# Delta levels: a filler projection in two halves around the second products, and two taps moved with it

**Profile.** One profiled execution on the slowest core, in us unless ns is written; L12 is line 12 of the kernel. 1 busy time (PEld: TensorE's weight loads), 2 busy tenths in 40 slices (PEclk: granted clock), 3 DMA queues, 4 the chain that ended last, 5 costly groups with the idle time before them and its releaser, 6 DMA issues. The chain is left out here.

```text
span 763.5 us, 16513 instructions; the slowest of 8 cores (750.7 to 763.5 us)
## 1 busy us (share of the span) xinstructions
PE 668.1 (88%) x6804; PEld 508.8 (67%) x6804; DVE 446.3 (58%) x951; ACT 320.9 (42%) x715; POOL 185.8 (24%) x189
## 2 busy tenths in 40 slices
PE   2968988889898888989999589999999998878998
PEld 1747777677876678768887355656665697645675
DVE  1669876887759768583454476666566234452111
ACT  2753561246431463301332276666556412452221
POOL 1004005510244003441324023333323100431121
PEclk9989999999999998987899699999999999799999
DMA  6060030302003020643400650000000079201700
GB/s 206 10 216 8 3 113 1 114 2 94 21 1 113 3 86 1 175 119 99 143 2 1 200 173 1 1 1 1 1 1 2 1 242 337 107 1 37 274 0 8
DMA packets 11162, 55.71 MB, mean 73 GB/s; under 512 B 2576, under 2 KB 4240, under 8 KB 6864
## 3 DMA queue, kind: packets, MB, share of 16 engines
q1 hardware_dynamic: 10944, 54.39, 22.2%
q10 hardware_dynamic: 144, 0.26, 0.1%
HBM read 54.46 MB, written 0.13 MB: 72 GB/s over the span
## 5 line engine op out<-in xcount | busy, mean ns | idle before, releaser
L1159 DVE SCALAR_TENSOR_TENSOR dn_ct<-dn_raw,dn_cw,dn_ct 128x256 f32<-128x256 f32 x192 | 88.6, 528 | 1.9 <-ACT dn_ct L988 1.7
L1645 POOL TENSOR_SCALAR mla_prob<-mla_prob,mla_rec 128x1601 f32<-128x1601 f32 x32 | 51.4, 1605 | 120.5 <-DVE mla_rec L1717 120.5
L709 PE MATMUL bank<-xnT,dn_w 128*128 128x256 f32 x256 | 66.2, 413 | 7.2 <-DMA dn_w<-in_dn_w 4.4
L1693 DVE TENSOR_REDUCE mla_nh<-bank 128x1 f32<-128x800 f32 x64 | 60.6, 987 | 11.5 <-PE bank L1575 11.2
L709 PEld LDWEIGHTS bank<-xnT,dn_w 128*128 128x128 f32 x256 | 51.1, 206 | 16.9 <-DMA dn_w<-in_dn_w 4.6
L1575 PE MATMUL bank<-mla_rot,mla_q 64*128 64x400 f32 (+1 forms) x256 | 56.4, 548 | 2.3 <-DVE mla_q L1563 1.6
L977 ACT ACTIVATE dn_raw<-bank 128x512 f32<-128x512 f32 x32 | 18.8, 595 | 83.8 <-PE bank L709 67.4
L1669 ACT ACTIVATE mla_prob<-bank,mla_nm 128x800 f32<-128x800 f32 x32 | 29.7, 930 | 56.8 <-DVE mla_nm L1696 56.8
L1609 PE MATMUL bank<-mla_PT,mla_kv 128*64 128x256 f32 (+1 forms) x416 | 51.1, 386 | 2.0 <-ACT mla_cT L1657 2.0
L1591 PE MATMUL bank<-ident,mla_prob 128*128 128x128 f32 x384 | 48.0, 273 | 2.2 <-DVE mla_PT L1706 2.2
L1591 PEld LDWEIGHTS bank<-ident,mla_prob 128*128 128x128 f32 x384 | 44.3, 144 | 3.5 <-DVE mla_PT L1706 3.2
(11 more groups left out here) (278 smaller groups left out, 1387.8 us busy)
## 6 DMA issues: line engine op xcount, KB each, us to landing
moe_ring<-in_m_w SPq DMA_DIRECT2D x16, 1152.0 KB, 15.9
dn_w<-in_dn_w SPq DMA_DIRECT2D x4, 2048.0 KB, 10.1
dn_wz<-in_dn_wz SPq DMA_DIRECT2D x4, 1024.0 KB, 10.2
dn_wo<-in_dn_wo SPq DMA_DIRECT2D x4, 1024.0 KB, 8.6
fold_square<-in_mla_square SPq DMA_DIRECT2D x4, 768.0 KB, 6.8
fold_wide<-in_mla_wide SPq DMA_DIRECT2D x4, 640.0 KB, 4.9
fold_low<-in_mla_low SPq DMA_DIRECT2D x1, 1536.0 KB, 8.9
ffn_gate<-in_f_gate SPq DMA_DIRECT2D x1, 1024.0 KB, 6.4
```

The lines of the kernel that those rows point to most:

```text
L709: last = nc.tensor.matmul(m.bank[:, bank, SEQ * a:SEQ * a + SEQ], w[:, k, 2 * hf + a, HW * ch:HW * ch + HW], m.xnT[:, k, :], start=(k == 0 ...
L1159: t.scalar_tensor_tensor(out=ct[s][:, ch, j], in0=raw[:, ch, j, i:i + SEQ], scalar=cw[s][:, j, ch, i:i + 1], in1=ct[s][:, ch, j], op0=ALU. ...
L1645: self.nc.gpsimd.tensor_scalar(self.prob[:, u % 2, :], self.prob[:, u % 2, :], self.rec[:, u % 2:u % 2 + 1], 1.0, ALU.mult, ALU.mult).then ...
L1693: nc.vector.tensor_reduce(self.nh[:, u % 2, half:half + 1], m.bank[:, 2 * half:2 * half + 2, 0:width], mybir.AxisListType.XY, ALU.max, neg ...
```

**Timings so far.**

- time, median of 3 (lowest to highest): 770.39 us (768.46 to 782.34)
- the profiled execution's own time: 765.28 us
- its span, slowest core: 763.5 us
- TensorE busy: 668.1 us, 88%
- VectorE busy: 446.3 us, 58%
- ScalarE busy: 320.9 us, 42%
- GpSimd busy: 185.8 us, 24%
- mean granted TensorE clock, that core: 0.949

**Reference program.**

```python
x = x + _L0_attn_ref(_layernorm(x), W_qkvz, W_ba, conv_w, ...)   # the part that is changed
...
qkvz = hidden_states @ W_qkvz                       # "projections"
conv = sum(conv_w[:, j] * xp[:, j:j + T, :] for j in range(K_CONV))   # "taps", K_CONV = 4
mixed = silu(conv)
...
M = where(strict, bc[..., :, None] * exp(diff) * einsum('nbhtd,nbhsd->nbhts', kc, kc), 0.0)
A = where(incl, scale * exp(diff) * einsum('nbhtd,nbhsd->nbhts', qc, kc), 0.0)
Tinv = solve_triangular(I + M, I, lower=True)       # "levels"
u0 = einsum('nbhts,nbhsd->nbhtd', Tinv, bc[..., None] * vc)
...
xg = o * silu(z)                                    # z is a projection too ("gates")
```

**Modification.** Each level's filler is computed in two parts: its first half (accumulated columns 0 to 255 of the bank) between the first and the second products, its second half behind the second products, where the whole was. The semaphore that tells ScalarE of the filler is raised behind the second half. In the last round `FILL[l]` goes in front and `("pad", l)` stays behind. In the list of jobs filler and pad move ahead of the `x` jobs. VectorE's four taps per level are split likewise: two between masking and subtraction, two behind.

```diff
     for l in range(1, TOP):
-        LEVEL_JOBS += two("t1", l) + two("x", l) + [FILL[l], ("pad", l)] + two("y", l)
+        LEVEL_JOBS += two("t1", l) + [FILL[l], ("pad", l)] + two("x", l) + two("y", l)
...
-                def gate_job(e, s, job):
+                def gate_job(e, s, job, halves=range(C)):
...
-                    bank = take(job, e, e - 1)
-                    for c in range(C):
+                    bank = take(job, e, e - 1) if halves[0] == 0 else bank_of(job)
+                    for c in halves:
...
-                    last.then_inc(pj.sem, 1)
+                    if halves[-1] == C - 1:
+                        last.then_inc(pj.sem, 1)
...
-                def project(e, jobs):
+                def project(e, jobs, halves=range(2)):
...
-                        bank = take(job, e, e - 1)
+                        bank = take(job, e, e - 1) if halves[0] == 0 else bank_of(job)
...
-                        for a in range(2):
+                        for a in halves:
...
-                        last.then_inc(pj.sem, 1)
+                        if halves[-1] == 1:
+                            last.then_inc(pj.sem, 1)
...
+                    def filler(l, side):
+                        if last_round(e):
+                            ahead((FILL[l], ("pad", l))[side])
+                        elif FILL[l][0] == "p":
+                            project(e + 1, [FILL[l]], [side])
+                        else:
+                            gate_job(e + 1, 1 - s, FILL[l], [side])
...
                             t1_products(l, c)
+                        filler(l, 0)
                         for c in range(C):
                             pe.wait_ge(vm.sem, vm.after(e, ("t1", l, c)))
                             pe.wait_ge(am.sem, am.after(e, ("y", l - 1, c)))
                             x_products(l, c)
-                        ahead(FILL[l])
-                        if last_round(e):
-                            ahead(("pad", l))
+                        filler(l, 1)
                         for c in range(C):
                             pe.wait_ge(vm.sem, vm.after(e, ("x", l, c)))
                             turns(l, c)
...
+                        ahead(2 * l + 2)
                         for c in range(C):
                             if l == 1:
                                 dve.wait_ge(gm.sem, gm.after(e, ("xi", c)))
                             x = X[:, c].rearrange("p m t n -> p t m n")
                             t.tensor_tensor(x, x, pair_of(("x", l, c)), ALU.subtract).then_inc(vm.sem, 1)
-                        ahead(2 * l + 2, 2 * l + 3)
+                        ahead(2 * l + 3)
```

**Effect.** Run time went up by 2.8%.

The changed kernel takes 793.31 us (median of 6, 786.80 to 833.87) against 771.25 us of the kernel before beside it: ratio 1.0279, 95% interval 1.0218 to 1.0341. I had forecast 770.5 us and no difference. It is slower by about 21 us.

The account below looks back on a forecast made before the run. TensorE was taken to bound the kernel where the change acts. Levels two to five +1.6 us, first levels -1.4 and last round +1 gave net about +1 us against 770: predicted 770.5 us, range 765 to 776.

Parts of the forecast that it names:

- a wait for a bank: Second tile's transposes wait until ScalarE has copied the level's own filler out: a new 0.49 us in every level.
- the whole wait ahead of the second products: Second products start 0.34 us late for VectorE's masking; half the filler, about 0.96 us, covers this wait.
- that term: Levels two to five of the first three rounds: +0.13 us each, twelve times, +1.6 us.
- half a filler taken from 2.22 us: First level of a round: half the filler, about 0.96 us, leaves about 1.1 of the 2.2 us wait.
- Priced at 1 us: Last round: VectorE's late copy of the pad's fold holds the same bank pair, +1 us, an estimate.
- The first levels: First level of each of the first three rounds: -0.96 + 0.49 = -0.5 us, three times, -1.4 us.
- The taps: VectorE's split fits: two of four taps (1.67 us) end when the first X subtraction becomes possible.
- The rival that it named: New wait lowers the granted clock in every level: 1.3 us in 20 levels, 796 us; slower by over 2%: 0.04.

**Why the prediction was wrong.**

The cause of the slower time is one line: filler and pad moved ahead of the x jobs (the second products) in the list that hands out the PSUM banks. With this line alone in the kernel before, everything else as it was, the time rose from 769.13 to 793.29 us (ratio 1.0345, 1.0284 to 1.0405), all of the change's loss and more. With all of the change but this line it was 771.51 us (1.0037). The prediction saw this line and found one of its costs, a wait for a bank. The step that failed is its sum: it priced the line by that wait alone, about 1 us net, and had nothing in it for TensorE's instruction fetch falling behind a weight load. The line does three things.

**It splits the transposes. Found, and priced too low.** The prediction saw that the second tile's transposes would wait for ScalarE's copy of the same level's filler, and put 0.49 us on it. With this line alone an undisturbed level went from 5.33 to 5.94 us: 0.61 us. The bank comes free when I said, 0.86 us after the first tile's transposes start (forecast 0.85), but without the wait the second tile's would have started after 0.30 us, not 0.36, and behind it they take 0.05 us more. Halving the filler gives back 0.38 (5.94 to 5.56 us), the whole wait ahead of the second products. So a level costs 0.23 us net where I had 0.13; over the twelve levels two to five of three rounds that term is 2.8 us instead of 1.6. (Two slips in the prediction weigh nothing: it took 0.36 us for a wait that its row shows as 0.34, and half a filler taken from 2.22 us leaves 1.26, not 1.1.)

**It lets a weight load get ahead of TensorE's instruction fetch. Missed altogether, and the largest part.** In the fifth level of rounds one and two TensorE stopped for 3.2 to 5.4 us in the middle of the second products, on every core, and then ran about 5 us at half clock (granted clock 0.50, the 1.2 GHz level). These levels grew from 6.7 and 5.4 us to 11.0 and 11.7. Holding the load back behind the level chain took the changed kernel from 1.0279 to 1.0095 of before, some 14 us, while it gave the kernel before only 0.0046; so the load is the cause of the stop. SyncE issues it, 2 MB of projection weights, when the fourth level's filler ends, and its first packet goes out 0.9 to 2.5 us later. TensorE's next 16 KB of instructions are fetched at nearly the same moment. With the load held back, so that nothing disturbs it, the fetch's packet starts as follows, counted from the fifth level's first transpose: with the old list 1.0 to 1.6 us behind it in round one and 0.8 to 1.0 us ahead of it in round two, with the changed kernel 1.7 to 2.2 us behind it in both. With the load in its place the packet of the changed kernel starts 2.9 to 5.5 us later than that, 3.7 to 6.0 us after the load's first packet and behind 79 to 105 of its 128 packets, where the kernel before has at most 13 ahead; the products resume about 2.4 us after it has started (99.12 to 101.53, 193.82 to 196.17 on one core). What decides the race is not shown. It isn't just whose first packet goes first: in four of sixteen cases the load's first packet came later than the undisturbed fetch would have, and the fetch was behind all the same. Nor is it shown what moves the fetch: the bank wait explains 0.6 us of it, and it moved by about 0.8 us in round one and 2.7 us in round two.

**It keeps the last round at half clock. Priced at 1 us, measured at 7.** The last round's chain took 49.2 us instead of 42.3 as a mean of eight cores (the medians are 47.4 and 42.4; one core took 56.6). Here is its third level in the changed kernel, core 5 (timeline of TensorE, then a window over it, and a window over the same level of the kernel before, core 0; the granted clock is the third column from the end):

```profile
365.56 0.69 PE L805 MATMUL bank<-ident,dn_xT 64*128 64x64 f32 x8 [0.66 <-DVE fold_f1B L1476]
366.18 1.98 PE L816 MATMUL bank<-dn_xT,dn_MT 64*64 64x64 f32 x64
368.10 3.67 PE L1459 MATMUL bank<-fold_f,fold_square 128*128 128x64 f32 x16
371.70 1.99 PE L825 MATMUL bank<-dn_Ec 64*64 64x64 f32 x64
```

```profile
365.40:379.20 13.80, 13.48 (x176) 12.03 (x177) 3.20 (x6) 3.07 (x8) 2.15 (x2) 0.50 0.53 148
362.98:371.80 8.82, 8.66 (x175) 7.70 (x174) 3.60 (x6) 3.26 (x7) 1.75 (x1) 0.83 0.46 118
```

The waits are small (0.66 us), as forecast; the loss is the clock. Over the third level it was 0.50 to 0.59 on the eight cores, where the same level before had 0.67 to 0.84, and the level took 13.3 us instead of 9.2. It stayed at the lower of its two levels (1.2 GHz) for about 17 us in one piece on seven cores and for 44 us on the eighth; before, for no more than 7 us in one piece within this round. TensorE was busy for 13.48 of the 13.80 us. The new list alone, in the kernel before, took the round to 50.5 us; the changed kernel with the old list had 44.1. So the list causes most of it. Putting both folding jobs behind the second products again left the round at 48.8 us. But what made the clock fall was not isolated: before, too, it falls in this round, for shorter stretches, and with the old list two of eight cores had a third level of 12 us.

**The first levels gained more than forecast.** I had -0.5 us for each of three; they fell by 1.1 to 1.4 us, to 6.4 us, because the second products no longer wait about 2 us and no longer run at half clock behind that wait, as they had in 7 of 24 cases. The half filler starts 1.2 us late all the same, for ScalarE's copy of the transposes of level zero, which now holds its bank.

**The taps were judged rightly.** The prediction gave their split neither a cost nor a gain. With the taps whole again and the rest changed the kernel took 789.75 us (1.0252, 1.0207 to 1.0298), the same level length of 5.56 us.

The sum by measured terms, means of eight cores: round one +5.0, round two +7.0, round three -0.2, last round +6.9, together 18.7 us. The prediction had about +1: its mechanism was there, but its sum had only waits that the code writes down. The rival that it named, a clock falling in every level, did not come; the clock fell in a few long stretches. That this rival's 796 us lies near the measured 793 is chance.

The Trainium skill, page "Runtime: NRT & Kernel Launch", section "Instruction fetch mechanics", says that an engine's instructions are refilled in 16 KiB blocks through a DMA queue that its sequencer drives, the cost being "mostly hidden". The trace agrees on the block (packets of 16,384 bytes on the instruction queue); here the cost was not hidden, 3.2 to 5.4 us at a time.

The page "DMA: Bandwidth & Descriptors" of the Trainium skill, section "Queues, rings and completion order", has each DMA engine take turns between its queues packet by packet, a packet being typically 9 to 17 descriptors. The trace doesn't show which of its records of 16,384 bytes form such a packet, so it neither confirms nor refutes this; it shows the instruction packet behind 79 to 105 of the load's records, five to six and a half for each engine.

**What to carry to other kernels.**

Where buffers are handed out in the order of a list, moving a job in the list moves other jobs' waits: go through every job whose buffer now has a new previous owner, and ask how late that owner's reader comes. Where an engine runs through thousands of tiny instructions, its instruction fetch is a transfer like any other: look at when large loads start against the instruction queue's packets, and try such a load at another place, as here behind the level chain (775.53 us instead of 793.31). And a wait called "issue" in the middle of a loop without waits is a sign of this, worth a look at the DMA queues before any theory of the code.

**What the runs showed of the hardware that I had not expected.**

- TensorE's instruction fetch had little lead in these dense products: with the load held back its packet started about 2.3 us ahead of the product at which TensorE had stopped before (96.75 and 99.09 us on one core), and still left a gap of 0.19 us.
- In round one a difference of about 0.8 us in when the fetch goes out undisturbed went with a stall of 3.2 us or more on every core, instead of at most 1.6 us in this level's second products.
- The stop costs about as much again behind it: after a stop of 3.74 us the clock was 0.50 for the next 5.3 us, and a half filler took 2.07 instead of 1.13 us.
- TensorE can be busy almost without a gap and yet stay at half clock: 13.48 of 13.80 us busy, granted clock 0.50, in the last round's third level.
